# Last layer by batches with norm and store by tile, and the shared expert's gate products spread among the routing's one-hots

### Which function is being tuned?

```python
def ffn0(x):                                  # third sublayer
    scores = softmax(x @ w_router.T)          # 64 experts
    topw, topi = top_k(scores, 6)
    combine = zeros((T, 64)).at[arange(T)[:, None], topi].add(topw)
    routed = sum(combine[:, e:e+1] * swiglu(x, wg[e], wv[e], wo[e]) for e in range(64))
    return routed + swiglu(x, swg, swv, swo)  # the shared expert

def ffn1(x):                                  # last sublayer
    h = x @ ternary_quantize(c_fc).T          # 256 -> 1024
    h = square(relu(h))
    xmax = maximum(max(h, -1), 1e-5)
    h = round(h / xmax * 255) / 255 * xmax
    return h @ ternary_quantize(c_proj)       # 1024 -> 256

x = layernorm(x + xattn1(x, ctx, ...))        # fifth
x = layernorm(x + ffn1(x))                    # sixth, the output
```

### What was edited?

Routing: the gate products of the shared expert's second four tiles come one after every second pair of one-hots (they were all behind the fourth), the block's expert number and the integer copy of the slots come behind the one-hots, and so do the turn and the copy that hand the number on. A table load of ScalarE comes ahead of eight copies.

Last layer: norm, turn, cast and rest go by batch, and two batches are turned and split inside the loop over tiles. The row maximum is taken of the Relu's output and then squared, beside the Square. The final norm goes by tile, seven of them on GpSimd, and each tile has its own store.

```diff
@@ sync
-            sp.wait_ge(normed, 48)
-            sp.dma_start(out.rearrange("b (t p) d -> p (b t) d", p=P), xres[:]).then_inc(x_stored, 16)
-            sp.wait_ge(x_stored, 32)
+            for t in range(TILES):
+                if t < TILES - 1:
+                    sp.wait_ge(out_normed, t + 1)
+                else:
+                    sp.wait_ge(normed, 41)
+                sp.dma_start(out.rearrange("b (t p) d -> p (b t) d", p=P)[:, t, :], xres[:, t, :]).then_inc(x_stored, 16)
+            sp.wait_ge(x_stored, 16 + 16 * TILES)
@@ tensor
             shared_down(range(NJ))
-            pe.wait_ge(route_vec, 3)
-            nc.tensor.transpose(ps[0:1, Y, 0:P], blk_expert[:], ident[:]).then_inc(route_mm, 1)
             shared_up(range(NJ, TILES))
...
+            pe.wait_ge(route_vec, 3)
+            nc.tensor.transpose(ps[0:1, Y, 0:P], blk_expert[:], ident[:]).then_inc(route_mm, 1)
             shared_down(range(NJ, TILES))
...
+            turn_last(0)
+            turn_last(1)
+            pe.wait_ge(ternary, 4)
             up(0)
+            turn_last(2)
             up(1)
+            turn_last(3)
             for t in range(TILES):
                 turn_h(t)
                 if t + 2 < TILES:
@@ gpsimd
+            for t in range(TILES - 1):
+                pool.wait_ge(ln_scale, 2 * (8 + t) + 2)
+                G.tensor_scalar(xres[:, t, :], xres[:, t, :], moments[:, t, 0:1], ln_rstd[:, t:t + 1], ALU.subtract,
+                                ALU.mult).then_inc(out_normed, 1)
@@ scalar
+            norm_table()
             for t in range(TILES):
                 act.wait_ge(xproj_ready, t + 1)
...
-            norm_scale(1)
+            norm_scale(1, True)
...
+            def scale_tiles(n, lo, hi):
+                act.wait_ge(ln_moments, n + 1)
+                f(ln_var[:, lo:hi], moments[:, lo:hi, 1], ACT.Ln, bias=eps_col[:]).then_inc(ln_scale, 1)
+                act.wait_ge(ln_scale, 2 * n + 1)
+                f(ln_rstd[:, lo:hi], ln_var[:, lo:hi], ACT.Exp, scale=-0.5).then_inc(ln_scale, 1)
...
+            def relu_squared(t):
                 act.wait_ge(h_ready, t + 1)
                 if t >= 2:
+                    act.wait_ge(h_max, t - 1)
                     act.wait_ge(hq_ready, t - 1)
-                for n in range(2):
-                    last = f(hid_f[:, t % 2, n * 512:(n + 1) * 512], bank(2 * (t % 2) + n), ACT.Relu, scale=f_scale[:, 0:1])
-                last.then_inc(h_relu, 1)
+                f(hid_r[:, t % 2], pair(2 * (t % 2)), ACT.Relu, scale=f_scale[:, 0:1]).then_inc(h_relu, 1)
                 act.wait_ge(h_relu, 2 * t + 1)
-                f(hid_f[:, t % 2], hid_f[:, t % 2], ACT.Square).then_inc(h_relu, 1)
+                f(hid_f[:, t % 2], hid_r[:, t % 2], ACT.Square).then_inc(h_relu, 1)
+
+            nc.scalar.preload_act_table_set("natural_log_exp_and_others")
+            scale_batch(0)
+            scale_batch(1)
+            copy_last(0)
+            cast(0, 0)
+            scale_batch(2)
+            cast(0, 1)
+            copy_last(1)
+            cast(1, 0)
+            scale_batch(3)
+            cast(0, 2)
+            cast(1, 1)
+            cast(1, 2)
+            for t in range(TILES):
+                relu_squared(t)
                 if t:
                     hqT_of(t - 1)
+                if t == 0:
+                    copy_last(2)
+                    cast(2, 0)
+                elif t == 1:
+                    copy_last(3)
+                    cast(2, 1)
+                    cast(3, 0)
+                elif t == 2:
+                    cast(2, 2)
+                    cast(3, 1)
+                elif t == 3:
+                    cast(3, 2)
+                if t >= 2:
+                    scale_tiles(8 + t - 2, t - 2, t - 1)
             hqT_of(TILES - 1)
-            norm_scale(5)
+            for t in range(TILES - 2, TILES):
+                scale_tiles(8 + t, t, t + 1)
@@ vector
-            then(V.tensor_scalar(late[:], blk_end[:], tok_id[:, 0:1], None, ALU.is_le))
-            then(V.tensor_reduce(blk_expert[:], late[:], AX.X, ALU.add))
-            V.tensor_scalar(blk_expert[:], blk_expert[:], E - 1.0, None, ALU.min).then_inc(route_vec, 1)
...
-            then(V.tensor_copy(slot_idx[:], slot[:]))
...
-                if t == 3:
-                    for j in range(NJ):
-                        hidden(NJ + j, j, j)
+                if t % 2:
+                    hidden(NJ + t // 2, t // 2, t // 2)
+            then(V.tensor_scalar(late[:], blk_end[:], tok_id[:, 0:1], None, ALU.is_le))
+            then(V.tensor_reduce(blk_expert[:], late[:], AX.X, ALU.add))
+            V.tensor_scalar(blk_expert[:], blk_expert[:], E - 1.0, None, ALU.min).then_inc(route_vec, 1)
+            then(V.tensor_copy(slot_idx[:], slot[:]))
             dve.wait_ge(hot_used, TILES)
...
+            def norm_tile(n, t):
+                dve.wait_ge(ln_scale, 2 * n + 2)
+                V.tensor_scalar(xres[:, t, :], xres[:, t, :], moments[:, t, 0:1], ln_rstd[:, t:t + 1], ALU.subtract,
+                                ALU.mult).then_inc(normed, 1)
...
+            def largest(t):
+
+                c = slice(t % 4, t % 4 + 1)
+                dve.wait_ge(h_relu, 2 * t + 1)
+                V.tensor_reduce(f_back[:, c], hid_r[:, t % 2], AX.X, ALU.max).then_inc(h_max, 1)
+                dve.wait_ge(h_max, t + 1)
+                then(V.tensor_scalar(f_max[:, c], f_back[:, c], f_back[:, c], 1e-5, ALU.mult, ALU.max))
+                V.reciprocal(f_rmax[:, c], f_max[:, c])
+                then(V.tensor_scalar(f_back[:, c], f_max[:, c], f_scale[:, 1:2], 1.0 / 255, ALU.mult, ALU.mult))
...
+            add_att(1, range(0, 4), 2)
+            norm_batch(0)
+            add_att(1, range(4, 6), 2)
+            norm_batch(1)
+            rest_of(0, 0)
+            add_att(1, range(6, 8), 2)
+            rest_of(0, 1)
+            norm_batch(2)
+            rest_of(1, 0)
+            norm_batch(3)
+            rest_of(1, 1)
+            largest(0)
             for t in range(TILES):
                 quantize(t)
+                if t == 0:
+                    rest_of(2, 0)
+                elif t == 1:
+                    rest_of(2, 1)
+                    rest_of(3, 0)
+                elif t == 2:
+                    rest_of(3, 1)
+                if t + 1 < TILES:
+                    largest(t + 1)
                 if t:
                     add_ffn(t - 1)
             add_ffn(TILES - 1)
-            norm(5)
+            norm_tile(8 + TILES - 1, TILES - 1)
```

More of the change, by code:

```diff
@@ L98 @@
 KH = HF // P
+CASTS = ((0, 0), (0, 1), (1, 0), (0, 2), (1, 1), (1, 2), (2, 0), (2, 1), (3, 0), (2, 2), (3, 1), (3, 2))
+CAST = {c: k for k, c in enumerate(CASTS)}
+RESTS = ((0, 0), (0, 1), (1, 0), (1, 1), (2, 0), (2, 1), (3, 0), (3, 1))
+REST = {c: k for k, c in enumerate(RESTS)}
 TURN = dict(x1=0, x2=1, att0=2, x3=3, x4=4)
@@ L317, in build @@
         hid_f = q_rot[:].rearrange("p a b -> p (a b)").rearrange("p (a b) -> p a b", a=2)
+        hid_r = q_st[:].rearrange("p a b c -> p (a b c)").bitcast(F32)[:, 0:2 * HF].rearrange("p (a b) -> p a b", a=2)
         hid_q = hid_int.rearrange("p a b -> p (a b)").bitcast(BF16).rearrange("p (a b) -> p a b", a=4)
-        f_max = sb("f_max", [P, 2])
-        f_rmax = sb("f_rmax", [P, 2])
-        f_back = sb("f_back", [P, 2])
+        f_max = sb("f_max", [P, 4])
+        f_rmax = sb("f_rmax", [P, 4])
+        f_back = sb("f_back", [P, 4])
         ksT = sb("ksT", [P, XPAIRS, TOK], BF16)
@@ L463, in build @@
         h_relu = sem("h_relu")
+        h_max = sem("h_max")
+        out_normed = sem("out_normed")
         hq_ready = sem("hq_ready")
@@ L1160, in _, with turn_last @@
             project_att(1, x_wo, range(4, TILES))
-            turn_x(4)
-            pe.wait_ge(ternary, 4)
+            def turn_last(b):
+                pe.wait_ge(normed, 32 + 2 * b + 2)
+                for k in range(KD):
+                    for t in range(2):
+                        last = nc.tensor.transpose(ps[:, 4 + b, k * 256 + t * P:k * 256 + (t + 1) * P],
+                                                   xres[:, 2 * b + t, k * P:(k + 1) * P], ident[:])
+                last.then_inc(x_turned, 1)
             def up(t):
+                if t < 2:
+                    pe.wait_ge(attended, 8 + 6 + 2 * t)
+                else:
+                    pe.wait_ge(h_relu, 2 * t - 3)
                 if t % 2 == 0:
-                    pe.wait_ge(part_cast, 9 + 2 * B + t // 2 + 1)
-                if t >= 2:
-                    pe.wait_ge(h_relu, 2 * t - 3)
+                    pe.wait_ge(part_cast, 9 + CAST[t // 2, 2] + 1)
                 for n in range(2):
@@ L1183, in turn_h @@
                     pe.wait_ge(hqT_copied, t - 1)
+                else:
+                    pe.wait_ge(xT_copied, 4 * TURN["x4"] + t + 1)
                 for k in range(KH):
@@ L1192, in down_f @@
                     pe.wait_ge(f_added, t - 1)
+                else:
```

(52 more changed lines are left out.)

### What did one profiled run look like?

The page is one execution under the profiler, slowest core; times in us unless marked ns, Lnnn a source line. Parts: engine busy times, 40 slices in busy tenths (PEclk is TensorE's granted clock), DMA queues, the critical chain, the costliest instruction groups (busy, mean ns, idle before and its releaser), DMA issues.

```text
span 1082.6 us, 15877 instructions
## 1 busy us (share of the span) xinstructions
PE 884.2 (82%) x5211; PEld 572.3 (53%) x5211; DVE 791.0 (73%) x1425; ACT 489.2 (45%) x910; POOL 387.7 (36%) x274
## 2 busy tenths in 40 slices
PE   7699999999999999777899999993039846877584
PEld 2366666666666666555767766763016632333442
DVE  6668888888888888897735556655457889988766
ACT  3635454544444444434343443443012364877364
POOL 2335555555555555541044332425730100000000
PEclk9889999999999999988889999997559976999797
DMA  5801111112121211008059998993320010000001
GB/s 172 296 21 64 58 63 58 65 57 73 55 80 56 75 56 60 4 5 246 6 172 311 316 318 255 296 245 92 107 58 1 1 78 5 5 7 3 1 1 39
DMA packets 53700, 105.04 MB, mean 97 GB/s; under 512 B 8369, under 2 KB 26169, under 8 KB 53145
## 3 DMA queue, kind: packets, MB, share of 16 engines
q1 hardware_dynamic: 47897, 88.76, 25.1%
q0 software_dynamic: 5760, 15.74, 5.7%
HBM read 87.34 MB, written 17.14 MB: 96 GB/s over the span
## 4 chain that ended last, share of the span: by engine, by line
PE 45%; DVE 29%; issue 8%; POOL 6%; ACT 6%; DMA 4%; SPq 2%; DVEq 0%; POOLq 0%; ACTq 0%
PE ps L849 5%; PE ps L673 5%; DVE row_max L2155 4%; PE ps L861 4%; PE ps L758 4%; POOL key_part L1310 4%; PE ps L638 4%; DMA y_dram<-y_out 2%; PE ps L628 2%; DVE state L1700 2%; PE ps L1105 2%; PE ps L686 2%; DVE on L1773 1%; DVE ss L1766 1%; PE ps L855 1%
## 5 line engine op out<-in xcount | busy, mean ns | idle before, releaser
L1231 POOL TENSOR_TENSOR state<-state,c_row 128x1024 f32<-128x1024 f32 x32 | 77.2, 2413 | 182.6 <-DVE state L1700 99.9
L673 PE MATMUL ps<-w_vg,xT 128*128 128x512 f32 x256 | 118.8, 608 | 8.5 <-DVE th L1724 8.5
L1282 POOL DMA_INDIRECT xg<-x_dram,tok_of x68 | 65.5, 963 | 149.8 <-PE ps L907 99.5
L849 PE MATMUL ps<-w_gv,xgT 128*128 128x352 f32 (+1 forms) x272 | 90.6, 478 | 1.3 <-DVE y_out L2020 1.3
L1224 POOL TENSOR_TENSOR drive<-du,b_row 128x1024 f32<-128x1024 f32 x32 | 90.2, 2819 | 0.2
L628 PE MATMUL ps<-xT,w_qks 128*128 128x512 f32 x192 | 85.0, 593 | 0.4 <-DMA w_qks<-in_wqks 0.4
L1711 DVE TENSOR_TENSOR aT<-ps,tri 128x768 f32<-128x768 f32 x64 | 60.0, 956 | 33.2 <-PE ps L638 32.7
L1700 DVE TENSOR_TENSOR_SCAN state<-decay,drive 128x1024 f32<-128x1024 f32 x32 | 83.9, 2626 | 0.0
L1339 ACT ACTIVATE probT<-ps 128x512 f32<-128x512 f32 x128 | 69.5, 594 | 29.5 <-PE ps L1091 29.0
L2155 DVE TENSOR_REDUCE row_max<-ps 128x4 f32<-128x1024 f32 x64 | 74.3, 1218 | 6.9 <-PE ps L1070 6.0
L673 PEld LDWEIGHTS ps<-w_vg,xT 128*128 128x128 f32 x256 | 47.3, 195 | 57.5 <-issue 45.3
(11 more groups left out here) (294 smaller groups left out, 2003.0 us busy)
## 6 DMA issues: line engine op xcount, KB each, us to landing
w_gv<-in_w_gv SPq DMA_DIRECT2D x68, 352.0 KB
w_dn<-in_w_dn SPq DMA_DIRECT2D x68, 176.0 KB
y_dram<-y_out SPq DMA_DIRECT2D x68, 128.0 KB, 6.6
b_row<-x_dbl_dram SPq DMA_DIRECT2D x16, 512.0 KB, 3.6
c_row<-x_dbl_dram SPq DMA_DIRECT2D x16, 512.0 KB, 4.7
y_dram<-blank SPq DMA_DIRECT2D x4, 1408.0 KB, 13.3
w_vg<-in_wvg SPq DMA_DIRECT2D x8, 512.0 KB, 3.3
w_qks<-in_wqks SPq DMA_DIRECT2D x8, 384.0 KB, 3.0
```

The costliest lines, as they stand in the source:

```text
L673: last = mm(bank(PJ + t % 2), xT[:, k, t * P:(t + 1) * P], w_vg[:, k, :], start=(k == 0), stop=(k == KD - 1))
L849: last = mm(ps[:, j, 0:2 * F], x_of(k), w(k), start=(k == 0), stop=(k == KD - 1))
L1231: G.tensor_tensor(state[:, n % 2], state[:, n % 2], c_row[:, j], ALU.mult).then_inc(read_out, 1)
```

### How fast was the old version?

| what | value |
|---|---|
| time, median of 3 | 1086.78 us (1085.54 to 1088.34) |
| the profiled execution's own time | 1084.44 us |
| span of that execution | 1082.6 us |
| TensorE busy | 884.2 us (82%) |
| VectorE busy | 791.0 us (73%) |
| ScalarE busy | 489.2 us (45%) |
| GpSimd busy | 387.7 us (36%) |
| granted TensorE clock, 1010 to 1020, 1020 to 1030, 1040 to 1050 us | 0.81, 0.51, 1.00 |
| VectorE busy in 1050 to 1060 and 1060 to 1070 us | 9.20 and 9.16 of 10 us |

### What was expected?

Routing was taken as bound by a VectorE, ScalarE and TensorE loop with two one-hot buffers, the last layer by a chain of latencies. 1.6 + 0.3 + 7.3 + 1.2 - 1.4 + 2.4 + 2.4 = 13.8 us gave 1073.0 us, range 1069.0 to 1078.0.

### Faster or slower?

New time over old: 0.9834, so faster.

With the change the kernel takes 1069.46 us in the median (1065.71 to 1070.87, 4 runs), beside 1087.38 us before (1085.54 to 1088.34, 4 runs): the ratio is 0.9834, 95% interval 0.9803 to 0.9865, that is 14.7 to 21.4 us less. The two profiled executions differ by 15.4 us of span, 1082.6 to 1067.2 us.

A forecast was written before the change was run, and what follows sets the result against it.

The forecast's parts named there:

- First product of the last layer earlier: Entry to the last layer: working by batch puts the first product near 1018.7 instead of 1026.03, a gain of 7.3 us.
- Maximum taken beside the square: Last layer: taking the maximum beside the square saves about 1.2 us once.
- Loop over tiles: Last layer's loop, 4.47 us a tile before: rests in VectorE's queue and a wait for scales cost 1.4 us in all.
- The ring: Last layer's loop: a Relu waits for the scale of a tile three back, about 4.75 us.
- The way to a slower time: Last layer's loop: nearly full VectorE and ScalarE make each tile grow 2 us and more, about 1091 us; slower 0.02.
- End of the kernel: After the loop: one normalization for eight, shift row gone, gains 2.4 us; a 128 KB last store gains 2.4 us.
- One-hots in routing: Routing: gate products spread into buffer waits let the fifth one-hot begin about 527.6; 1.6 us gained, more if TensorE's clock holds.
- Earlier table load: ScalarE's table load, placed earlier ahead of the last layer, gives 0.3 us.
- Small operations moved behind the one-hots: Routing: these were hidden under earlier matmuls, so no gain was counted for moving them.
- Both leads of routing reach the end: Expert stage starts with the token list, so the gains of 1.6 and 0.3 us should reach the kernel's end.

### Why was the prediction right, and where its terms were off?

The forecast was 1073.0 us, 13.8 less than before, in a range of 1069.0 to 1078.0; 1069.46 was measured, half a microsecond inside the lower end. The direction and the order of the parts held. The sum fell short in the main by two terms: 2.0 us in routing, and 1.6 in the loop of the last layer over its tiles.

The main cause of the outcome is the last layer, worked batch by batch and ended tile by tile: with that part of the change alone the kernel took 1071.28 us beside 1086.97, and from the output projection just ahead of the layer to the end the traces show 78.0 us before, 63.7 with the change, 64.3 with this part alone.

- **First product of the last layer earlier, forecast 7.3 us: right.** From the start of the output projection it comes after 13.99 us instead of 21.46, 7.5 less. With norms, turns and casts of all tiles put back ahead of it, and nothing else, it came after 21.62, and the kernel took 1077.23 us.
- **Maximum taken beside the square, forecast 1.2 us once: right.** From the first tile's Relu to its quantization it takes 2.96 us instead of 4.14, 1.2 less. From the first product to that quantization the two traces have 7.37 us instead of 8.77, but this holds the product too, whose clock varies: it was 7.86 us in a kernel whose last layer was the one of before. No kernel undid this step alone.
- **Loop over tiles, forecast 1.4 us longer: wrong in size and sign.** From the first quantization to the last tile's moments it takes 39.23 us instead of 39.43. The forecast charged the rests that enter VectorE's queue, and a ring in which a Relu waits for the scale of a tile three back, at 4.75 us a tile. The ring is there, at 4.58 us a tile where it had been 4.47, and from the third quantization to the eighth the loop did grow, by 1.1 us (22.05 to 23.18). In a kernel whose scales all came behind the loop the quantizations stood 0.7 us closer from first to last. What the forecast missed are the first tiles, as it took 4.47 us for every tile of before. From the second to the third quantization the old kernel took 7.46 us, with TensorE's product at a lowered clock (4.28 us for the 2.75 of a later one); with turns and casts in the loop it takes 5.49. What was counted as a burden there stood in a wait. With turns, casts and rests taken out of the loop again it took 7.31, and the loop grew to 40.16 us. The way to a slower time, each tile growing by 2 us and more, did not come.
- **End of the kernel, forecast 4.8 us: right.** From the last moments it takes 3.14 us instead of 8.37, 5.2 less: 2.5 from the scale and norm, 2.8 from the store. With one scale, eight norms on VectorE and one store behind the loop again it took 8.21, and the kernel 1072.93 us. A store of 128 KB took 1.7 us from issue to landing in the median, the one of 1 MB 4.5. The Trainium skill, page "DMA: Bandwidth & Descriptors", section "Anatomy of one DMA — SWDGE (gpsimd) path", fits a transfer from GpSimd's path as 2.0 us and the bytes at 436 GB/s; by that the two would take an estimated 2.3 and 4.4 us. These come from SyncE's queue, and the trace agrees for the large store and is below it for the small one.
- **One-hots in routing, forecast 1.6 us and more if the clock holds: the size was off.** From the first product of one-hots to the token list it takes 16.30 us instead of 19.90, 3.6 less. Of this 1.5 is the queue on VectorE, near the forecast: the fifth one-hot starts 5.87 us after that first product instead of 7.34. The other 2.1 lie behind it, where TensorE's clock had fallen: the fifth and sixth tile's products take 3.26 us instead of 5.47. The forecast named the clock and gave it no number. Its price varied: in the two other kernels with the four gate products in one piece the stretch took 19.06 and 19.12 us, so the clock cost 1.3 there. With the gate products in one piece, all else as changed, the clock was 0.73 in the window of 528 to 532 us; in pairs it was 1.00, and the stretch took 16.83. The Trainium skill, page "TensorE: Matmul & The Clock Gate", section "What's actually happening", says that the throttled state is the default and that activity releases it. The trace agrees: the clock was 0.50 in the window after the long wait (2.55 us), and 1.00 throughout where the waits were short (1.3 us at most).
- **Earlier table load, forecast 0.3 us: right.** From the first turn of the second layer's output to its norm the trace has 11.89 us instead of 12.16.
- **Small operations moved behind the one-hots, forecast nothing: nothing to be seen.** The first one-hot came 0.83 us earlier after that norm, and its product waited 0.69 us longer for the shared products, 0.14 us net; from that norm to the first product of one-hots eight profiles have 27.9 to 29.3 us, so 0.14 can't be told from chance.
- **Both leads of routing reach the end: left open.** With only the changes ahead of the last layer the kernel was 4.3 to 9.2 us faster, so the lead isn't swallowed. Yet with only the gate products put back in one piece the kernel took 0.9855 of the time before (0.9797 to 0.9912), beside 0.9834 with the whole change, which holds a loss of 3 us and none. The expert stage took between 194.5 and 201.1 us in eight profiles, with no change to it, so the totals cannot say how much of 3.6 us arrives.

Summed, the changed stretches gain 3.6 + 0.3 + 0.1 + 7.5 + 1.4 + 0.2 + 5.2 = 18.3 us; the medians differ by 17.9, with 14.7 to 21.4 in the interval. The two profiles differ by 15.4, since the one after began routing 1.5 us late and lost 1.4 us from the token list to the output projection, both in work left as it was.

### What carries over to other kernels?

Where all tiles pass a chain of short steps together, let the first batch go through alone and put the later batches' steps into the waits of the loop; count such a step at nothing where an engine waits there already, and look at the first tiles of the loop apart from the steady ones. Work queued in one piece on the engine that feeds TensorE can cost twice: here four gate products on VectorE cost 1.5 us in its queue and 1.3 to 2.1 in the clock of the products after it. Cut into single pieces that fit a wait they cost nothing, in pairs only the excess over it, 0.5 us. Judge a gain of three microseconds by its stretch in the trace when another stage of the kernel swings by six from one profile to the next.

### What was not expected of the hardware?

A normalization of 128x256 took 0.40 us on VectorE and 1.73 us on GpSimd, in the mean of seven. It took 2.25 us in the first, 1.72 or 1.73 in five where VectorE worked beside it, and 1.22 in the one at 1061.43, which fell whole into a wait of VectorE's (3.1 us, to 1062.90); the rows are two of the seven:

```profile
1053.47 1.72 POOL L1366 TENSOR_SCALAR xres<-xres,moments,ln_rstd 128x256 f32<-128x256 f32 x1 [2.85 <-ACT ln_rstd L1372]
...
1061.43 1.22 POOL L1366 TENSOR_SCALAR xres<-xres,moments,ln_rstd 128x256 f32<-128x256 f32 x1 [1.66 <-ACT ln_rstd L1372]
```

The Trainium skill, page "GPSIMD Engine Reference", section "8. Key points", says that GpSimd shares its interfaces to on-chip memory with VectorE and contends with some of its instructions; the durations of 1.72 and 1.22 agree with that, but no run took VectorE's work away to test it. Only the last tile's norm stands on the path, and that one is VectorE's. The expert stage, unchanged in every kernel, took 194.49 to 201.14 us in eight profiles; what sets it was not looked into.
